# Sixteen instead of fourteen projection tiles ahead of the recurrence, six of them in front of the inverse

### What is the reference?

```python
x = x + 0.5 * ffn(layernorm(x))          # 1024 x 1024 complex-structured linear map
h = layernorm(x)                          # per core: 2048 tokens x 1024
q, k, v = conv4(h @ Wq.T), conv4(h @ Wk.T), conv4(h @ Wv.T)   # causal depthwise, 4 taps
g, beta = log_sigmoid(h @ Wg.T), sigmoid(h @ Wb.T)            # 16 heads of 64
k = k / norm(k);  q = q / 8
for t in range(2048):                     # gated delta rule, state S of 64 x 64 per head
    delta = outer(k_t, v_t - S.T @ k_t)
    S = exp(g_t) * S + beta_t * delta
    o_t = S.T @ q_t
x = x + o @ Wo.T
x = x + 0.5 * ffn(layernorm(x))
```

### What does the change do?

`EARLY`, the number of a slab's projection tiles that lie ahead of its chain, goes from 14 to 16; `AHEAD`, those of them in front of the inverse, is 6 where 4 was written out. Eight tiles are left for the chain: in each chunk one half in the gap and one in the update. The key norms' PSUM bank goes from 0 to 1, and with it TensorE's wait for their logarithm goes from before the first chunk's first product to before its state product. In the last slab the FFN halves F11a and F11b go from the chain's first two updates to steps 9 and 10 of the inverse, T14 is first of the trailing steps, and the two FFN halves after it lie around other work.

```diff
-EARLY = 14
+EARLY = 16
+AHEAD = 6
 def gap_unit(c):
-    return 5 * (c // 2) + 2 * (c % 2)
+    return 2 * c
@@
-UPDATE = {24: "F11a", 25: "F11b", 26: "W12b", 28: "T12 W13b", 29: "F12b", 30: "W14b T13"}
-END = "F13b W15a W15b T14 F14a F14b T15 F15a F15b"
-ADDED = {24: "F11a", 25: "F11b", 26: "W12a W12b", 28: "W13a W13b", 29: "F12a F12b", 30: "W14a W14b", 31: "F13a"}
+UPDATE = {26: "W12b", 28: "T12 W13b", 29: "F12b", 30: "W14b T13"}
+END = "T14 W15a W15b F13b F14a T15 F14b F15a F15b"
+ADDED = {26: "W12a W12b", 28: "W13a W13b", 29: "F12a F12b", 30: "W14a W14b", 31: "F13a"}
-NORMED = {27: "N12", 28: "T12", 29: "N13", 30: "T13", 31: "N14"}
+NORMED = {27: "N12", 28: "T12", 29: "N13", 30: "T13"}
 def gate_bank(sl, x):
-    return (4, 2, 0, 1)[x] if sl == 0 else (4, 0, 4, 3)[x]
+    return (4, 2, 0, 1)[x] if sl == 0 else (4, 1, 4, 3)[x]
 def pe_key_norms(e, m, s, sl):
     if sl > 0:
-        e.wait_ge(s.iP, SLAB * sl)
+        e.wait_ge(s.iB, SLAB * sl)
@@ pe_inverse
-        if 4 + k < EARLY and sl + 1 < NSLAB:
-            pe_projection(e, m, s, sl + 1, 4 + k)
+        if AHEAD + k < EARLY and sl + 1 < NSLAB:
+            pe_projection(e, m, s, sl + 1, AHEAD + k)
         elif k == 1:
             pe_behind(e, m, s, behind(sl, "T3"))
+        elif k in (SLAB + 1, SLAB + 2) and sl + 1 == NSLAB:
+            pe_behind(e, m, s, behind(sl, ("F3a", "F3b")[k - SLAB - 1]))
@@ pe_invert, dve_invert
-        for n in range(4):
+        for n in range(AHEAD):
@@ pe_chain
-    if nx < NSLAB:
-        e.wait_ge(s.gA, at(G_A, nx, "lnss"))
     pe_solved_values(e, m, s, SLAB * sl)
 ...
         if ch > 0:
             e.wait_ge(s.dV, at(D_V, ch - 1, "sm"))
+        if chl == 0 and nx < NSLAB:
+            e.wait_ge(s.gA, at(G_A, nx, "lnss"))
@@ dve_inverse
-        if 3 + k < EARLY and sl + 1 < NSLAB:
-            dve_conv(e, m, s, sl + 1, 3 + k)
+        if AHEAD - 1 + k < EARLY and sl + 1 < NSLAB:
+            dve_conv(e, m, s, sl + 1, AHEAD - 1 + k)
+    if sl + 1 == NSLAB:
+        dve_behind(e, m, s, behind(sl, "F3a F3b"))
@@ vector_program
-    dve_behind(e, m, s, trailing("F13b W15a W15b F14a F14b F15a F15b"))
+    dve_behind(e, m, s, trailing("W15a W15b F13b F14a F14b F15a F15b"))
@@ act_invert
-        act_conv(e, m, s, sl + 1, 3)
+        for n in range(3, AHEAD):
+            act_conv(e, m, s, sl + 1, n)
@@ act_inverse
-        if 4 + k < EARLY and sl + 1 < NSLAB:
-            act_conv(e, m, s, sl + 1, 4 + k)
+        if AHEAD + k < EARLY and sl + 1 < NSLAB:
+            act_conv(e, m, s, sl + 1, AHEAD + k)
@@ act_chain
+        if ch == NCH - 1:
+            act_behind(e, m, s, trailing("N14"))
@@ pool_chain
-            splits = {1: (0, 1), 2: (2, 3), 3: (4, 5), 4: (6,)}.get(chl, ())
+            splits = {2: (0, 1), 3: (2, 3), 4: (4, 5), 5: (6,)}.get(chl, ())
```

### What did one profiled run look like?

One profiled execution on the slowest core, in us unless ns is written; L12 is line 12 of the kernel. 1 busy time (PEld: TensorE's weight loads), 2 busy tenths in 40 slices (PEclk: granted clock), 3 DMA queues, 4 the chain that ended last, 5 costly groups with the idle time before them and its releaser, 6 DMA issues.

```text
span 772.7 us, 25026 instructions; the slowest of 8 cores (762.1 to 772.7 us)
## 1 busy us (share of the span) xinstructions
PE 630.7 (82%) x8992; PEld 341.5 (44%) x9104; DVE 552.4 (71%) x916; ACT 366.9 (47%) x716; POOL 297.2 (38%) x409
## 2 busy tenths in 40 slices
PE   4888999869978888788798887888888788276896
PEld 3334444424435554444355443443555444145453
DVE  6575897785787859858897588788877986633453
ACT  2365786535436544434375444435645345144332
POOL 4243331231363344361542443616335335380222
PEclk9999999995589999979999999999999999687899
DMA  9689997842445524132454632415455311153102
GB/s 216 177 212 245 255 286 282 270 126 17 72 48 146 97 72 118 43 51 84 46 148 144 188 91 69 83 52 55 144 174 167 81 12 23 34 76 113 58 30 81
DMA packets 135807, 90.59 MB, mean 117 GB/s; under 512 B 103428, under 2 KB 107892, under 8 KB 134742
## 3 DMA queue, kind: packets, MB, share of 16 engines
q1 hardware_dynamic: 111624, 79.18, 36.4%
q0 software_dynamic: 5056, 9.23, 8.2%
q10 hardware_dynamic: 19008, 0.59, 1.4%
HBM read 68.04 MB, written 32.05 MB: 130 GB/s over the span
## 4 chain that ended last, share of the span: by engine, by line
PE 55%; DVE 17%; issue 15%; ACT 5%; DMA 4%; POOL 2%; ACTq 1%; DVEq 1%; SPq 0%; POOLq 0%
PE ps L549 11%; PE ps L465 10%; PE ps L773 5%; PE ps L561 4%; DVE xtmp L1060 3%; PE ps L651 2%; DVE cacc L958 2%; PE ps L441 2%; PE ps L733 2%; PE ps L644 2%; DVE cacc L949 2%; PE ps L702 2%; PE ps L744 2%; DVE xs L1064 2%; DVE ma L1027 1%
## 5 line engine op out<-in xcount | busy, mean ns | idle before, releaser
L549 PE MATMUL ps<-x2s,wring 128*128 128x512 bf16 x389 | 99.0, 401 | 8.8 <-issue 4.1
L949 DVE SCALAR_TENSOR_TENSOR cacc<-ps,cconvw,cacc 128x510 f32<-128x510 f32 x96 | 71.1, 741 | 20.0 <-ACT cacc L1244 18.2
L1444 POOL TENSOR_SCALAR lncol<-lncol 128x1 f32<-128x1 f32 x48 | 13.5, 280 | 186.5 <-ACT lncol L1176 182.8
L465 PE MATMUL ps<-wR,xTt 128*128 128x512 bf16 x239 | 66.5, 400 | 21.1 <-ACT xTt L1194 16.8
L913 DVE SCALAR_TENSOR_TENSOR R<-ps,R 128x512 f32<-128x512 f32 x64 | 43.7, 685 | 49.5 <-PE ps L465 49.5
L958 DVE SCALAR_TENSOR_TENSOR cacc<-ps,cconvw,cacc 128x511 f32<-128x511 f32 x96 | 71.7, 747 | 8.1 <-issue 0.3
L1244 ACT ACTIVATE cacc<-ps,cconvb,cconvw 128x509 f32<-128x509 f32 x96 | 74.1, 772 | 0.0
L880 DVE BATCH_NORM_STATS2 lnst<-R 128x6 f32<-128x512 f32 x96 | 63.7, 686 | 8.1 <-DMA R<-x 2.4
L773 PE MATMUL ps<-wring,oT 128*128 128x512 bf16 x241 | 59.9, 392 | 9.5 <-DVE vst L974 7.3
L1661 POOL TENSOR_TENSOR Sm<-Sm,cols 128x512 f32<-128x512 f32 x31 | 32.3, 1043 | 86.8 <-DVE Sm L1137 84.7
L561 PE MATMUL ps<-x2s,wring 128*128 128x512 bf16 x213 | 55.0, 385 | 6.9 <-issue 4.9
(11 more groups left out here) (147 smaller groups left out, 1406.0 us busy)
## 6 DMA issues: line engine op xcount, KB each, us to landing
wring<-scr_w SPq DMA_DIRECT2D x96, 256.0 KB, 4.2
R<-x SPq DMA_DIRECT2D x16, 512.0 KB, 10.5
scr_r<-R SPq DMA_DIRECT2D x16, 512.0 KB, 10.7
R<-scr_r SPq DMA_DIRECT2D x16, 512.0 KB, 6.7
out<-R SPq DMA_DIRECT2D x16, 512.0 KB, 4.7
scr_x2t<-x2b SPq DMA_DIRECT2D x3, 1024.0 KB, 6.7
x2s<-scr_x2t SPq DMA_DIRECT2D x3, 1024.0 KB, 6.9
wring<-wk POOLq DMA_DIRECT2D x4, 512.0 KB, 11.1
```

The source lines that it names most:

```text
L465: mm = e.matmul(m.pp[bank], m.xTt[i % 2][:, j * 128:(j + 1) * 128], w[:, (j % 4) * 512:(j % 4) * 512 + 512], start=(f == 1 and j == 0), st ...
L549: mm = e.matmul(m.pp[tile_bank(sl, n)], slot[:, j * 128:(j + 1) * 128], m.x2s[:, j * 512:(j + 1) * 512], start=(j == 0), stop=(j == 7))
L949: e.scalar_tensor_tensor(acc[:, 2:512], ps[:, 0:510], m.convw(1, n), acc[:, 2:512], ALU.mult, ALU.add).then_inc(s.cv1, 1)
```

### How fast was the old version?

| what | us |
|---|---|
| median of 3 runs | 773.77 (770.9 to 788.58) |
| profiled execution, its own time | 774.34 |
| its span, slowest core (cores 762.1 to 772.7) | 772.7 |
| busy TensorE matmul / weight load | 630.7 (82%) / 341.5 (44%) |
| busy VectorE | 552.4 (71%) |
| busy ScalarE / GpSimd | 366.9 (47%) / 297.2 (38%) |
| chain that ended last: PE, DVE, issue, ACT, DMA | 55%, 17%, 15%, 5%, 4% |

### What happened to the run time?

Slower: a run takes 0.61% more time than it did.

The changed kernel took 780.65 us (median of 17 runs, 774.72 to 795.52) where the kernel before took 774.57 us in the same rounds (17 runs). The ratio is 1.0061, 95% interval 1.0037 to 1.0085: about 4.7 us slower. The ratios in this document leave out the executions in which the cores of a die were granted a lower clock and took some per cent longer, which happens to either kernel; the medians take in all of them. Timed again it was 1.0046 (1.0014 to 1.0079). The profiled execution of the changed kernel is at the fast end of its range, 775.19 us, beside 774.34 us for the one before, so the profiles are compared stage by stage and not by their spans.

What follows compares the result with a forecast made beforehand. TensorE and VectorE both bound the inverse and chain, so moving tiles mostly moves time. Gains of 3.6 us (three slabs), 1.9 (last slab) and 2.9 (end), together 8.4 off 773.8, gave 765 us, 757 to 773 in eight of ten.

Steps and rivals of the forecast that it cites:

- The inverse ends about 4.6 us later: Slab's inverse: two moved tiles put 4.6 us of VectorE work ahead of its first addition, with hardly a pause there.
- 4.6 to 5 us off the chain: Chain of each of three slabs: sheds 3.9 us on TensorE and 4.6 on VectorE, so 4.6 to 5 us shorter.
- 1 us from the wait for the key norms: Start of the chain: wait for the key norms' logarithm, 0.60 us of ScalarE plus hand-over, about 1 us, leaves.
- 1.9 us net in the last slab: Last slab: moved FFN halves save about 2.9 and some 1 us, cost back about 2 us in the inverse.
- 2.9 us at the end: End of the kernel: two waits of 1.43 us for a transposed tile covered by other work, 2.9 us saved.
- The strongest way to the other side: Inverse pays the whole 4.6 us, chain held by hand-overs gives back only 2 us; about 777 us.

Runs made afterwards that it cites:

- the second comparison: The changed kernel, no edit, timed again over five rounds beside the kernel before: 780.8 us beside 777.26, ratio 1.0046 (1.0014 to 1.0079).

### Why was the prediction wrong?

The prediction was 765 us, 8.4 us faster; the kernel became 0.61% slower (1.0037 to 1.0085), 780.65 us beside 774.57 us in the same rounds.

The main cause: moving two projection tiles ahead of the chain costs 4.5 to 5.1 us in each of three slabs for certain, and what the chain should give back is partly eaten by late instructions. Large transfers at the start of the chain hold back the DMA packets that bring TensorE's next instructions. TensorE then stands still in the middle of a loop, for up to 4.76 us, and in part of the cases runs at half its clock for a while after. With these transfers made small or earlier (120 of 128 rows left out of eight loads and eight stores of x, two casts of the weight Wo put earlier), the changed kernel ran at 0.9892 of the kernel before, and the kernel before with the same edit at 0.9967: the change was then worth 5.8 us less time by these ratios (3.5 us by the medians) instead of 4.7 us more.

Point by point:

- "The inverse ends about 4.6 us later": right. Two convolutions of three VectorE passes of 0.75 us stand ahead of the inverse's first addition, and the stretch from the block inverses to that addition grew by 4.5, 5.1 and 4.8 us in slabs 0 to 2. The steps behind it kept their length.
- "4.6 to 5 us off the chain, and 1 us from the wait for the key norms": this step failed. The chain and the turn behind it (up to the first exponential of the next slab's M stage) shrank together by 3.6, 5.0 and 4.1 us, not by 5.6 to 6. The term that was missing, put at nothing without a reason, is the late instructions. Against the same kernels with little traffic, the three chains lost 1.6, 1.7 and 1.1 us in the kernel before, and 4.0, 2.7 and 3.0 us in the changed one: 9.8 us instead of 4.4, 5.4 us more.
- With the traffic cut in both kernels the step comes near its number: chain and turn shrank by 6.4, 6.2 and 5.9 us. That is in part luck. The chain itself gave 4.2 to 4.4 us, and 1.6 to 2.1 us came in the turn, which the sum did not name. The wait for the key norms' logarithm gave 0.3 us and not 1: TensorE's wait between the inverse's last copy and the chain's first product went from 0.76 to 0.43 us (mean of three slabs and eight cores).
- The trace of before already had the missing term: a pause of 2.44 us put down to "issue" (the engine waited for nothing that the profile shows) stood in the chain of waits at 434.12 us, in the middle of a group of products, and I carried it over as if it were a fixed part of the chain. It was not fixed: over three slabs and eight cores the chain took 32.4 to 36.3 us before and 28.7 to 35.5 us after.
- "1.9 us net in the last slab": right. The last chain became 3.9 us shorter, the inverse there 2.1 us longer.
- "2.9 us at the end", from two waits of 1.43 us for a transposed tile: failed. The end became 0.8 us shorter. The transpose of token tile 14 now comes first, and TensorE waits 0.72 us for the normed tile in front of it and 1.33 us for that of tile 15. The last slab and the end alone, with the tiles left as they were, measured 3.5 us faster where the two terms had 4.8.
- The strongest way to the other side, as named, was a chain held by hand-overs between the engines that gives back only 2 us, 777 us. The time was near and the mechanism another: without the traffic the chain gave back all.

Why the changed kernel pays more for the same transfers can be read from the traces of the four kernels, each with one profiled execution, mean of eight cores, the three chains together. In the kernel before, the pauses in TensorE's instructions take 4.7 us, but TensorE's waits for VectorE fall from 4.0 us (little traffic) to 1.5 us beside them: 2.6 us of the pauses lie where TensorE would have waited anyway. The moved tiles took VectorE's work, and with it these waits, out of the chain. In the changed kernel nothing is left for the pauses, now 6.4 us, to hide behind. The same products also keep TensorE busy 3.4 us longer with the traffic, where it was 2.2 us: it spends 6.8 us of the chains at a granted clock of 0.50, 4.7 us in the kernel before, and none in either kernel with little traffic. So of the 5.4 us, about 2.6 are lost cover, 1.6 longer pauses and 1.2 slower products. This is read from traces; no run changes one of the three alone. Why the pauses are longer is open. That the two casts end later against the chain is not the reason: on core 4 they do (5.8 us after the inverse's last copy, 4.9 before), but over the eight cores they end earlier, 3.6 us after it where it had been 5.0 us.

Shown by experiment: that the transfers cause the pauses. Putting two casts of Wo earlier, with nothing else changed and nothing left out, brought slab 0's chain from 32.1 us (29.4 to 35.5) to 28.1 us in every core. For slabs 1 and 2 it is shown by cutting the loads and stores of x, both at once.

Not explained is the rest of the time. The forecast and the measured ratio are about 13 us apart. The late instructions in the chains are 5.4 us of it, and the end of the kernel 2.1 us. The slowest of eight cores sets the time: in the second comparison the cores' mean went from 768.1 to 770.7 us and the slowest core's from 775.3 to 778.9 us, 1 us more. Some 4 to 5 us have no place. The timed kernels put 9 to 11 us on the transfers (1.0046 or 1.0061 against 0.9925), and the chains of the profiled executions show 5.4 of them. The sum by stages of the profiled executions gives about 0.5 us faster from slab 0's front on, the M stages not counted, but that execution of the changed kernel is the second fastest of 17. The tiles alone were 0.35% slower (1.0002 to 1.0068), the last slab alone 0.45% faster (0.9929 to 0.9981). Their product is 0.999, and the whole measured 1.0061 and 1.0046; whether the two parts disturb each other is open.

### What carries over to other kernels?

Before work is moved out of a latency-bound stage, look for pauses put down to "issue" inside a loop without waits, and set their ends beside the instruction queue's packets in the DMA view: in a stage with many short instructions, instructions that come late behind large transfers stop the engine. Then ask what covers these pauses now: waits for another engine do, and moving that engine's work away takes the cover off (here 2.6 us of 4.7). Spread or move such transfers first, then move the work; here two casts put earlier gave 4 us back in one chain, of which 1.2 us went into the stretch before the inverse. Compare a stage over all cores: a range of several us between cores that do the same work is a sign of such an outside cause, and the slowest core pays it.

### What did the runs show of the hardware?

- Pauses of more than 1 us between the products of one loop without a wait ended 1.2 to 1.7 us after a 16 KB packet of the instruction queue had landed, in all 38 cases of the changed kernel's trace and, at 1.2 to 1.6 us, in all 40 of the kernel before (eight cores each).
- Such a packet began as a queue of large transfers came to its end: at 271.5 us behind casts that ended at 271.4, at 278.8 us behind casts that ended at 279.3. Over the eight cores of both kernels it began between 1.5 us before and 0.3 us after the last 32 KB piece of the two casts had landed.
- In the stretch after a pause of 4.7 us the granted clock was 0.50 for 4.3 us, while 1.00 was granted all through the chains of slabs 0 to 2 of the two kernels with little traffic.
- In eight cores with the same program the chain varied by up to 6.8 us with the transfers and by at most 0.6 us without them (slabs 0 to 2).
